# Perceiver layer on one core: the last block's values in halves, and maxima taken behind the next unit's first mask

### What does this kernel compute?

```python
q = _w8a8_linear(x, wq, bq)            # 128 x 512
k = cond @ wk.T + bk                   # 12544 x 512
v = cond @ wv.T + bv                   # 12544 x 512
scores = jnp.einsum('bhnd,bhld->bhnl', q, k) * inv_sqrt_d + mask[:, None]
attn = jax.nn.softmax(scores, axis=-1)
o = jnp.einsum('bhnl,bhld->bhnd', attn, v)
x = x + _w8a8_linear(o, wo, bo)
```

### What was edited?

The values of the last two chunks (the last block) are projected in two halves of 256 columns (eight heads each), so these chunks have 12 groups instead of 8. The first halves are needed by head groups 0 and 1, the second by 2 and 3. The groups of the last two blocks are ordered anew and laid on the pairs by a new table; in two pairs, two groups go between the pair's scores. Of the matmuls of `stay_warm` in the last block, 16 of 32 are left. From block 1 on, `unit_min` of a unit comes behind the first of the four masks of the next unit. The GLA weights wq, wk and wg are loaded before the last chunk's groups are done, the ring's slots and the steps of the splits for the last chunks change with the order.

```diff
-        (7, 0): (3, 1), (7, 1): (2, 4), (7, 2): (7, 1), (7, 3): (0, 1),
-        (8, 0): (3, 1), (8, 1): (5, 1), (8, 2): (0, 1), (8, 3): (2, 1)}
+        (7, 0): (3, 1), (7, 1): (7, 1), (7, 2): (2, 4), (7, 3): (0, 4),
+        (8, 0): (1, 1), (8, 1): (3, 1), (8, 2): (0, 1), (8, 3): (2, 1)}
 def parts_of(c):
-    return G + (KB0 if c == 0 else KB) // P
+    return G + (KB0 if c == 0 else KB) // P * halves_of(c)
+
+def halves_of(c):
+    return 2 if c >= NB - 2 else 1
+
+def tile_in_chunk(c, k):
+    return (k - G) % (KB // P), (k - G) // (KB // P)
...
-        + [(_c, 1), (_b, 2), (_b, 3)] + [(_c, k) for k in (2, 4, 5, 6, 7, 3)]
+        + [(_c, 1), (_b, 2), (_b, 3)] + [(_c, k) for k in ((2, 4, 5, 6, 7, 3) if _s < BLOCKS - 2 else (4, 5, 6, 7, 2, 3))]
-GROUPS += [(_a, k) for k in (0, 1, 4, 5, 6, 7)] + [(_b, k) for k in (0, 1, 4, 5, 6, 7)]\
-    + [(_a, 2), (_b, 2), (_a, 3), (_b, 3)]
+GROUPS += [(_a, k) for k in (0, 4, 5, 6, 1, 7)] + [(_b, k) for k in (0, 4, 1, 5, 6)]    + [(_a, 2), (_b, 7), (_b, 2), (_a, 8), (_a, 9), (_a, 3), (_a, 10), (_b, 3), (_a, 11)] + [(_b, k) for k in (8, 9, 10, 11)]
...
-        return 173 + (0, 3, 6, 8, 10, 12, 14, 16)[q]
-    return 190 + (0, 2, 4, 5, 6, 7, 8, 8)[q]
+        return 173 + (0, 2, 4, 6, 8, 10, 13, 15)[q]
+    return 190 + (0, 3, 5, 8, 10, 13, 15, 16)[q]
+
+def between(p):
+    return 2 if p in (ALL_PAIRS - PAIRS - 3, ALL_PAIRS - 3) else 1
...
-                        keys = a[:, cc, (k - G) * P:(k - G + 1) * P]
-                        mm = nc.tensor.matmul(to[:, :], keys, b[:, cc, :], start=(m == 0), stop=(m == 11))
+                        tile, part = tile_in_chunk(c, k)
+                        w = C // halves_of(c)
+                        mm = nc.tensor.matmul(to[:, 0:w], a[:, cc, tile * P:(tile + 1) * P],
+                                              b[:, cc, part * w:(part + 1) * w], start=(m == 0), stop=(m == 11))
...
-                for n in todo[0:1]:
+                for n in todo[0:between(p)]:
                     project(n, 0)
                     project(n, 1)
-                if p >= ALL_PAIRS - 2:
+                if p >= ALL_PAIRS - 1:
                     stay_warm(8, "a")
...
-                if p > ALL_PAIRS - PAIRS + 3:
+                if p > ALL_PAIRS - PAIRS + 5:
                     stay_warm(4, "a")
...
-                if q == 0 and s >= 1:
-                    take_drop(s - 1)
-                mask_unit(2 * p)
-                if p >= 1:
+                first, rest = range(1), range(1, HEADS)
+                if s == 0:
+                    mask_unit(2 * p)
+                    if p >= 1:
+                        turn(2 * p - 2)
+                    unit_min(2 * p)
+                    mask_unit(2 * p + 1)
+                else:
+                    mask_unit(2 * p, first)
+                    if p > PAIRS:
+                        unit_min(2 * p - 1)
+                    if q == 0:
+                        take_drop(s - 1)
+                    mask_unit(2 * p, rest)
                     turn(2 * p - 2)
-                unit_min(2 * p)
-                mask_unit(2 * p + 1)
+                    mask_unit(2 * p + 1, first)
+                    unit_min(2 * p)
+                    mask_unit(2 * p + 1, rest)
...
-                unit_min(2 * p + 1)
+                if s == 0 or p == ALL_PAIRS - 1:
+                    unit_min(2 * p + 1)
```

More of the change, by code:

```diff
@@ L141 @@
         _late = block_of(_c) < BLOCKS - 1 and _c == chunks_of(block_of(_c))[-1]
-        SPLITS.setdefault(first_group(_c) - ((4, 3, 2, 2) if _late else (5, 4, 3, 3))[_k], []).append((_c, _k))
+        _ahead = (3, 3, 2, 2) if _c == NB - 2 else (3, 3, 2, 2) if _c == NB - 1 else (4, 3, 2, 2) if _late else (5, 4, 3, 3)
+        SPLITS.setdefault(first_group(_c) - _ahead[_k], []).append((_c, _k))
 def groups_through(c):
@@ L151, in groups_for_keys, with groups_for_values @@
     return max(PLACE[(c, g)] for c in chunks_of(s)) + 1
-def groups_for_values(s):
-    return max(PLACE[(c, k)] for c in chunks_of(s) for k in range(G, parts_of(c))) + 1
+def groups_for_values(s, g):
+    return max(PLACE[(c, k)] for c in chunks_of(s) for k in range(G, parts_of(c))
+               if tile_in_chunk(c, k)[1] <= g // (G // halves_of(c))) + 1
 def groups_at(p):
@@ L438, in load_expert, with load_gla @@
                       .then_inc(expert_landed[e % EXPERT_SLOTS], 16)
+            def load_gla(where, what):
+                sp.dma_start(where[:, :, :], what.rearrange("(c p) n -> p c n", p=P)).then_inc(gla_landed, 16)
+            sp.wait_ge(projected, groups_through(NB - 2))
+            for where, what in ((w_gq, g_wq), (w_gk, g_wk), (w_gg, g_wg)):
+                load_gla(where, what)
             sp.wait_ge(projected, ALL_GROUPS)
@@ L445, in _ @@
                 sp.dma_start(where, what).then_inc(tail_landed, 16)
-            for where, what in ((w_gv, g_wv), (w_gg, g_wg), (w_go, g_wo), (w_gq, g_wq), (w_gk, g_wk)):
-                sp.dma_start(where[:, :, :], what.rearrange("(c p) n -> p c n", p=P)).then_inc(gla_landed, 16)
+            for where, what in ((w_gv, g_wv), (w_go, g_wo)):
+                load_gla(where, what)
             sp.wait_ge(applied, BLOCKS * G)
@@ L526, in apply @@
                 if n % G == 0:
-                    pe.wait_ge(kept, groups_for_values(s))
+                    pe.wait_ge(kept, groups_for_values(s, 0))
                     if s >= 1:
                         pe.wait_ge(folded, s)
+                if g == G // 2 and s == BLOCKS - 1:
+                    pe.wait_ge(kept, groups_for_values(s, g))
                 a, b = halves[0], halves[-1] + 1
@@ L609, in _ @@
                     turn_weight(wo_q, ("a",), (2, 3)).then_inc(wo_turned, 1)
-                for n in todo[1:2]:
+                for n in todo[between(p):2]:
                     project(n, 0)
@@ L788, in evict @@
                 else:
-                    tile = tiles_before(c) + k - G
+                    at, part = tile_in_chunk(c, k)
+                    tile = tiles_before(c) + at
+                    w = C // halves_of(c)
                     if tile >= V_SLOTS:
                         act.wait_ge(applied, G * (block_of_tile(tile - V_SLOTS) + 1))
-                    nc.scalar.activation(v_ring[:, tile % V_SLOTS, :], ps_group[n % 2][:, :], ACT.Copy)\
-                      .then_inc(kept, 1)
+                    nc.scalar.activation(v_ring[:, tile % V_SLOTS, part * w:(part + 1) * w], ps_group[n % 2][:, 0:w],
+                                         ACT.Copy).then_inc(kept, 1)
             def evict_and_split(n):
@@ L1003, in _ @@
                 move_quarters(2 * p + 1)
-                for n in todo[1:]:
+                for n in todo[between(p):]:
                     for c, cc in SPLITS.get(n, ()):
@@ L1044, in rounded, with mask_unit @@
                 return nc.vector.tensor_scalar(dst, tmp, -QMAX, None, ALU.max)
-            def mask_unit(u):
+            def mask_unit(u, heads=range(HEADS)):
                 s, t = u // UNITS, tile_of(u)
@@ L1051, in mask_unit @@
                     dve.wait_ge(mask_landed[t], 16 * NI * (s + 1))
-                for r in range(HEADS):
+                for r in heads:
                     dve.wait_ge(scored, HEADS * u + r + 1)
```

### What did one profiled run look like?

One profiled execution on the slowest core, in us unless ns is written; L12 is line 12 of the kernel. 1 busy time (PEld: TensorE's weight loads), 2 busy tenths in 40 slices (PEclk: granted clock), 3 DMA queues, 4 the chain that ended last, 5 costly groups with the idle time before them and its releaser, 6 DMA issues. The chain is left out here.

```text
span 940.6 us, 27594 instructions
## 1 busy us (share of the span) xinstructions
PE 910.7 (97%) x10826; PEld 645.5 (69%) x10833; DVE 675.3 (72%) x1665; ACT 588.9 (63%) x1556; POOL 367.4 (39%) x1021
## 2 busy tenths in 40 slices
PE   4999999999999999999999999999999999788998
PEld 4767677777777777777777777777776665445886
DVE  6577586667666766676667666766679988856885
ACT  5366675666666666666666666666667766443874
POOL 3234442443244324432443244324434333201796
PEclk9999999999999999999999999999999999998999
DMA  8211211111111111111111111111111101692691
GB/s 228 97 46 47 35 47 46 55 27 47 47 55 27 47 46 55 28 47 46 55 27 46 46 54 29 46 47 55 27 47 46 23 5 45 225 350 78 221 354 41
DMA packets 85650, 69.18 MB, mean 74 GB/s; under 512 B 55424, under 2 KB 75792, under 8 KB 82064
## 3 DMA queue, kind: packets, MB, share of 16 engines
q1 hardware_dynamic: 85136, 67.41, 24.1%
q10 hardware_dynamic: 384, 0.00, 0.0%
HBM read 67.14 MB, written 0.26 MB: 72 GB/s over the span
## 5 line engine op out<-in xcount | busy, mean ns | idle before, releaser
L810 ACT ACTIVATE prob<-prob,neg_max 128x384 f32<-128x384 f32 (+2 forms) x576 | 329.7, 576 | 42.1 <-DVE neg_max L1078 41.8
L1058 DVE CUSTOM_DVE_ANT_0 prob<-bank_s,mask_sb,neg_max 128x384 f32<-128x384 f32 (+2 forms) x288 | 155.8, 579 | 174.6 <-PE bank_t L507 162.7
L1070 DVE STREAM_TRANSPOSE probT<-prob 128x1536 f32<-128x1536 f32 (+3 forms) x145 | 234.4, 1616 | 0.7 <-ACT prob L810 0.7
L981 POOL COPY nm_raw<-nm_raw 64x4 f32<-64x4 f32 x144 | 26.3, 183 | 341.2 <-issue 306.3
L1058 DVE CUSTOM_DVE_ANT_0 prob<-bank_t,mask_sb,neg_max 128x384 f32<-128x384 f32 (+2 forms) x288 | 155.2, 577 | 0.0
L942 POOL TENSOR_TENSOR c_lo<-raw,c_hi 128x512 fp32r<-128x512 f32 (+1 forms) x96 | 123.2, 1294 | 75.9 <-ACT c_hi L776 75.9
L986 POOL COPY nm_raw<-nm_raw 32x8 f32<-32x8 f32 x576 | 105.4, 183 | 33.5
L507 PE MATMUL bank_t<-k_ring,q_sb 32*32 32x384 f32 (+1 forms) x2048 | 111.8, 480 | 0.0
L507 PE MATMUL bank_s<-k_ring,q_sb 32*32 32x384 f32 (+1 forms) x2048 | 109.8, 480 | 1.3 <-DVE nm_raw L1058 1.3
L810 ACT ACTIVATION_READ_ACCUMULATOR prob<-prob,neg_max 128x1 f32 x576 | 109.2, 190 | 0.0
L536 PEld LDWEIGHTS bank_o<-probT,v_ring 128*32 128x32 f32 x3200 | 84.1, 110 | 21.8 <-issue 19.9
(11 more groups left out here) (240 smaller groups left out, 1566.8 us busy)
## 6 DMA issues: line engine op xcount, KB each, us to landing
raw<-in_ctx_rest SPq DMA_DIRECT2D x24, 1024.0 KB, 4.9
expert<-in_wg SPq DMA_DIRECT2D x16, 512.0 KB, 5.9
expert<-in_wu SPq DMA_DIRECT2D x16, 512.0 KB, 6.9
expert<-in_wd SPq DMA_DIRECT2D x16, 512.0 KB, 9.1
mask_sb<-in_mask SPq DMA_DIRECT2D x112, 48.0 KB, 2.3
wk_nat<-in_wkT SPq DMA_DIRECT2D x4, 256.0 KB, 6.4
wv_nat<-in_wvT SPq DMA_DIRECT2D x1, 1024.0 KB, 8.4
wq_nat<-in_wq SPq DMA_DIRECT2D x4, 256.0 KB, 7.9
```

The source lines that it names most:

```text
L810: nc.scalar.activation(held, held, ACT.Exp, bias=neg_max[s % 2][:, n:n + 1], scale=-1.0, accum_out=row_sum[s % 2][:, n:n + 1]).then_inc(pr ...
L981: nc.gpsimd.tensor_copy(held[0:2 * Q, 1, heads], held[2 * Q:P, 0, heads]).then_inc(quarter_moved, 1)
L1058: nc.vector.tensor_tensor_reduce(out=prob[u % PROB_SLOTS][:, r, 0:w], in0=ps_head[r][:, 0:w], in1=mask_sb[:, t, 0:w], scale=-1.0, scalar=n ...
L1070: nc.vector.transpose(probT[:, pair_slot(p), a:b, 0:tiles_of(s), Q * (u % 2):Q * (u % 2 + 1)], prob[u % PROB_SLOTS][:, a:b, 0:cols_of(s)] ...
```

### How fast was the old version?

| | us |
|---|---|
| median of 3 runs | 940.95 |
| the profiled execution, its own time | 942.3 |
| its span | 940.6 |
| TensorE busy | 910.7 (97%) |
| VectorE busy | 675.3 (72%) |
| ScalarE busy | 588.9 (63%) |
| GpSimd busy | 367.4 (39%) |
| block 7, by VectorE's first and last masks | about 676 to 752 |
| block 8, up to the last transposition's start | about 752 to 811 |

### Did it help?

New time over old: 0.9969, so close to no change.

The changed kernel takes 938.81 us, the median of 22 runs (937.09 to 943.37), against 941.75 us (22 runs, 939.90 to 943.71). The ratio is 0.9969, with a 95% interval of 0.9961 to 0.9977: faster by 2.9 us, where 8 us were forecast. The time lies 0.8 us above the range that was given. The profiled execution took 937.39 us, with a span of 935.7 us.

The account below looks back on a forecast made before the run. The prediction took TensorE to bound the kernel up to the last two of nine blocks, with VectorE's work closer in block 8. It summed 941 - 6 (block 7) - 2 (block 8) = 933 us, range 928 to 938.

Parts of the forecast that it names:

- Blocks 1 to 6 unchanged: Blocks 1 to 6: TensorE's, the new order of the maxima only fills VectorE's idle time; 0 us.
- The fear that late maxima would make the evictions late: Blocks 1 to 6: maxima behind a waiting mask cost 0.25 us in 48 pairs, 12 us, giving 945; slower 0.05.
- Block 7, forecast at 6 us off: 676 to 752 us: 6.5 us of TensorE work leaves, 6 us counted, 76 to 70.
- VectorE's own 65.4 us then limit it nearly as much: Block 7: VectorE's busy time limits the block nearly as much once TensorE loses 6.5 us; 6 us taken off.
- The last block, forecast at 2 us off: Block 8, 752 to 811 us: both engines near 54 us and hard to mesh, 59 to 57.
- the order's gain: Block 8: the gap before GpSimd's maxima goes, 0.38 us in some 13 units and 1.3 once, 5.9 us.
- the price of a half: Blocks 7 and 8: a half group of 256-column matmuls, each starting every 0.12 us, costs 1.44 us.
- A full group was priced at 2.74: Blocks 7 and 8: twelve 512-column matmuls, one starting every 0.23 us, cost 2.74 us.
- the matmuls that only keep TensorE busy: Block 8: dropping 16 of 32 warming matmuls saves about 3.5 us, leaving TensorE 4 us more work.
- the meshing: Block 8: both engines near 54 us were called hard to mesh, so only 2 us were taken off.

Follow-up runs that it names:

- the order alone: Kernel before with only VectorE's new order of masks and maxima, groups and all 32 warming matmuls as before: 939.84 us, ratio 0.9981.
- the layout alone: Changed kernel with VectorE's old order; halves, group places, 16 fewer warming matmuls and earlier weight loads stay: 939.56 us, ratio 0.9970.
- the uneven table: Changed kernel with block 7's groups placed as before the change, three in each of the first two pairs: one run, 946.2 us.

### Why was the prediction right in direction and wrong in size?

**What decided the result.** The change has two parts that draw on the same slack of the last block. The mask-first order of VectorE saves time only where VectorE sets the pace; the layout (half groups of values, in new places) brings TensorE's work into just that block. Blocks are measured here from one transposition of the rescaling factors on TensorE to the next. Alone, the order made the last block 3.06 us shorter (58.50 to 55.44 us); alone, the layout took 4.36 us off the block ahead of it, block 7 (75.07 to 70.71), and added 1.15 us to the last block. Together they gave 3.67 us in block 7 and nothing in the last (58.50 to 58.68). That TensorE held it is shown by a run of the changed kernel with a third of the products of the 11 halves left out: the last block fell to 55.76 us, and VectorE's wait for scores from 6.2 to 2.0 us. One correction goes with the 58.50 us: from 777.3 to 780.7 us the kernel before ran at a granted clock of 0.50, one group took 4.53 us and not 2.94, and VectorE waited 0.77 us behind it. At full clock, by estimate, the order alone gains 2.3 to 3.1 us there, and the whole change loses 0.2 to 1.0.

**Blocks 1 to 6 unchanged: right.** The forecast said that there the new order only fills idle time of VectorE. Each block from 2 to 6 took 94.17 us, and block 1 took 92.85, before, after, and in the kernel with the order alone. The fear that late maxima would make the evictions late, which would have given 945 us, did not come true.

**Block 7, forecast at 6 us off, measured at 3.67.** The forecast took 6.5 us of TensorE's work out of the block and let only VectorE's own 65.4 us of work limit it. The step "VectorE's own 65.4 us then limit it nearly as much" put the floor in the wrong place: what failed is the overlap of the two engines. TensorE's projections fell from 49.74 to 42.78 us, 6.96 us, as much as was hoped. But the scores took 3.16 us more (13.89 to 17.05), and that is in the main no matter of VectorE's sum: with half of the transpositions left out, 11.8 us of VectorE's work, the block fell by 0.86 us only. The scores of two units share four PSUM banks, so the second waits for the masks of the first, 2.2 us; a full group between them (2.9 us) covers that, a lone half (1.6 us) doesn't, and those scores took 1.92 us and not 0.86. That stands once in the changed kernel, for 1.06 us. The first pair of the block, where the rescaling and a transposition stand between the masks, has another 1.46 us. Keys and values that are projected in the group right ahead of what needs them cost waits of 0.78 and 0.61 us. Of the 6 us forecast, the order takes back 0.7: with the order alone the block took 75.79 us against 75.07, and the layout alone did 0.69 us better than both. That the cost is VectorE's standing 0.14 to 0.17 us between a transposition and the first mask of the next unit is read from the timeline and was not tried apart.

**The last block, forecast at 2 us off, measured at nothing.** Three terms were mis-sized. The first is the order's gain: 0.38 us in 13 units and 1.3 us once, which make 6.2 and not the 5.9 us that were written. VectorE's waits for the maxima from 752 to 811 us are 5.9 us in 13 waits, the one of 1.3 us among them; that one lies ahead of the last block's mark at 757.75, and 5.0 us lie behind it. With the order alone 1.4 us of them stayed, and a unit's time went from 3.37 to 3.10 us, 0.27 and not 0.38, as a smaller wait took the place of the old one. So 2.3 to 3.1 us and not 5.9 were there to be had.

The second is the price of a half: 1.44 us, twelve distances of 0.12; it costs 1.57, as the first matmul behind the scores takes 0.22. A full group was priced at 2.74 and costs 2.94 between scores. The third is the matmuls that only keep TensorE busy, of which 16 were dropped: their share fell by 5.3 us (12.17 to 6.89, waits among them) where 3.5 were forecast, which went the other way. On ten halves and four full groups, projections rose from 19.24 to 27.62 us, and by 10.0 us if the 1.6 us of lower clock are taken off the figure before.

The sum was taken as if both engines had slack to give; in truth one block can be relieved of VectorE's gaps or be given TensorE's work, and was given both.

**The sum.** 8 us were forecast; the blocks give 3.67 - 0.18 = 3.5 us, or 2.7 if the lower clock cost the kernel before the full 0.8 us, and the medians 2.9. Part of what is left lies outside the span from the first to the last instruction: the time less the span was 1.7 to 1.9 us in all 19 runs of the kernel before made beside the experiments, and in all ten with the order alone, but 2.4 to 2.8 us in 8 of the 22 runs of the changed kernel and in 5 of the ten with the layout alone. So it goes with the layout; why, no run shows. The range of 928 to 938 us was too narrow at its upper end: it had no room for either block to give less than was counted, while the forecast itself called the meshing hard.

### What carries over to other kernels?

Two improvements that both claim the slack of one stage are not to be summed; work out the stage's time with both in it, engine by engine. Work that fills the time between two users of a single-buffered bank has a least useful size: what the other engine needs to free the bank (here at least 2.2 us), so it is better to lay two halves together, or one beside other work, than to leave one alone. And work moved from a block bound by one engine pays only if it is laid evenly: the same groups, with three in each of the first pairs and with the last chunk's groups in their old order, took block 7 from 71.4 back to 73.6 us even with the clock's part taken off, in one run. Last, look at the granted clock of the very stage that is compared: 3.4 us at the lower level, in the kernel before alone, made its last block look up to 0.8 us longer than it is.

### What did the runs show of the hardware?

- A matmul of 256 columns with its own 128 x 128 weights starts every 0.12 us, one of 512 every 0.23. The first one behind tiles of 32 x 32 takes 0.10 us more, so small groups between scores pay it more often.
- In the run with the uneven table the granted clock was 0.66 from 742 to 747 us. Ahead of it TensorE had stood for 1.26 us in front of the scores at 739.97 and had done nothing but scores from 737.9 to 741.8. Matmuls of 512 columns then started 0.43 us apart and not 0.23. The Trainium skill, "TensorE: Matmul & The Clock Gate", section "What's actually happening", says that a gate passes either half or all of the clock's pulses, which are the two levels of 1.2 and 2.4 GHz; the distances here agree with that. In the kernel before, with all 32 warming matmuls of the last block (matmuls whose result nobody reads), the clock was 0.50 from 777.3 to 780.7 us, the level of 1.2 GHz; ahead of it TensorE had done nothing but scores from 773.29 to 776.32 us, with 0.54 us of standing, and then four matmuls of a group. With the order alone and all 32 warming matmuls, and in the changed kernel with 16 of them taken out, the clock stayed at 1.00 through both blocks.
- On VectorE a mask that follows a transposition starts 0.14 to 0.17 us after its end, while the next mask behind a mask starts before the first has ended (0.41 us apart at a duration of 0.48).
